# Three-layer macaron block: register load, copy order and DVE operations of the expert stages, routing of the last lot, and scaling in the attention are changed

## The edit

- On PE the load of the expert number into a register moves from the start of `down` (after the transpose and its waits) to behind `up`.
- On ACT the copy of the next tile's transposed rows comes before the relu of this tile, except in the tiles that share the experts with attention steps.
- On DVE the scaling of rows (`scale`, `xn`) becomes an operation with two tensor sources, the second one broadcast, and the copy of the bias becomes a maximum of the tile with itself.
- The routing of the last lot is dealt out over four places in each of tiles 7 to 13; most waits for an operation's own result now stand one place later. POOL stores the six tiles of that lot in a row behind the scatter of tile 8, and scatters otherwise follow tile by tile.
- The two drains of POOL in the attention go; the stores of the other lots come at the end of a step and begin at step 43.
- The mean and epsilon of the sums of squares go from an operation of DVE into the scale and bias of ACT's logarithm.
- The scratch write of 352 columns is 480 columns after scatters and the last lot's stores, and is left out after the last two scatters.

The diff, cut to its core (the routing of the last lot is cut where it only goes on in the same way):

```diff
 PLACE_AT = {42: 0, 54: 1, 59: 2}
-STORE_AT = {45: (0,), 46: (1, 2), 49: (3,), 50: (4,), 52: (5, 6), 53: (7, 8), 54: (9, 10), 55: (11, 12), 56: (13, 14), 57: (15, 16),
-            58: (17, 18), 59: (19,), 60: (20, 21), 61: (22, 23), 62: (24, 25)}
+STORE_AT = {43 + j: (j,) for j in range(12)} | {55: (12, 13), 56: (14, 15), 57: (16,), 58: (17, 18), 59: (19,),
+                                                60: (20, 21), 61: (22, 23), 62: (24, 25)}
...
 FIRST_ROWS = 3
-DRAIN_AT = (45, 55)
 PAUSE = 352
-LAST_STORES = {9: 2, 10: 2, 11: 1, 12: 1}
-CATCH_UP = (15, 18, 21, 24)
+LONG_PAUSE = 480
+STORES_BEHIND = 8
...
 DRAIN_SECOND = {2: (66, 67), 3: (68,)}
-LAST = {"norm": 3, "inverse": 5, "logits": 5, "hot": 6, "seen": 7, "rank": 9, "place": 8,
-        "ends": 9, "gaps": 10, "experts": 11, "offsets": 12}
+LAST = {"norm": 3, "inverse": 6, "logits": 4, "rank": 9}
...
-            def pause():
+            def pause(columns=PAUSE):
...
                     pool.wait_ge(paused, pauses[0])
-                nc.gpsimd.memset(Unread[:], 0.0).then_inc(paused, 1)
+                nc.gpsimd.memset(Unread[:, 0:columns], 0.0).then_inc(paused, 1)
...
             def gather(t):
...
                     bounds_check=N_EXP * CAP - 1, oob_is_err=False).then_inc(lot_out[i], 16)
-                pause()
+                pause(LONG_PAUSE if i == LAST_LOT else PAUSE)
             def scatter(t):
...
                     bounds_check=N_TILES * P - 1, oob_is_err=False).then_inc(ring_moved[t % R_X2], 16)
-                pause()
+                if t < S_TILES - 2:
+                    pause(LONG_PAUSE)
             def fetch(j):
...
             def step(n):
-                if n in DRAIN_AT:
-                    nc.gpsimd.drain()
-                for k, j in enumerate(STORE_AT.get(n, ())):
-                    pool.wait_ge(exp_ready, 2 * n + k)
-                    place([i for i, (a, b) in enumerate(ROUTE_LOTS) if a <= j < b][0], j)
...
                     lot_layernorm(N_LOT + 1 + POOL_NORM_AT[n])
+                for k, j in enumerate(STORE_AT.get(n, ())):
+                    pool.wait_ge(exp_ready, 2 * n + k)
+                    place([i for i, (a, b) in enumerate(ROUTE_LOTS) if a <= j < b][0], j)
...
             nc.gpsimd.drain()
-            last = list(range(*ROUTE_LOTS[LAST_LOT]))
-            owed = []
...
                     lot_logits(LAST_LOT)
-                owed.append(t)
-                pool.wait_ge(y_ready, S_TILES + t + 1)
-                for _ in range(LAST_STORES.get(t, 0)):
-                    place(LAST_LOT, last.pop(0))
-                for _ in range(0 if t in LAST_STORES else 2 if t in CATCH_UP else 1):
-                    scatter(owed.pop(0))
+                scatter(t)
+                if t == STORES_BEHIND:
+                    for j in range(*ROUTE_LOTS[LAST_LOT]):
+                        place(LAST_LOT, j)
...
-                def down(t):
+                def down(t, e):
                     n = K0 + t
-                    e = pe.value_load(tile_expert(k, t), min_val=0, max_val=N_EXP - 1)
...
                             step(n)
-                        if t == LAST["rank"]:
-                            rank(len(ROUTE_LOTS) - 1)
...
                         up(t)
+                    if t >= 1:
+                        e = pe.value_load(tile_expert(k, t - 1), min_val=0, max_val=N_EXP - 1)
+                    if k and t == LAST["rank"]:
+                        rank(LAST_LOT)
...
                     if t >= 1:
-                        down(t - 1)
+                        down(t - 1, e)
...
                                 step(n)
-                            if t == LAST["inverse"]:
-                                inverse_deviation(N_LOT + len(ROUTE_LOTS))
+                        first = not tail(K0 + t) and not (k and t in DRAIN_SECOND)
+                        if first and t + 1 < S_TILES:
+                            x_evacuate(t + 1)
                         relu(t)
-                        if t + 1 < S_TILES:
+                        if k and t == LAST["inverse"]:
+                            inverse_deviation(N_LOT + len(ROUTE_LOTS))
+                        if not first and t + 1 < S_TILES:
...
                     act.wait_ge(rn_ready, b - 1)
-                nc.scalar.activation(Rr[:, u], Ss[:, u], ACT.Ln).then_inc(ln_ready, 1)
+                nc.scalar.activation(Rr[:, u], Ss[:, u], ACT.Ln, scale=1.0 / HD, bias=Eps[:, 0:1]).then_inc(ln_ready, 1)
...
                         dve.wait_ge(xsT_ps, n - 1)
-                    ts_(Xr[:, n % 2, :], xs[:, u, 0:P], xs[:, u, P:P + 1], xs[:, u, P + 1:P + 2],
-                        ALU.mult, ALU.add).then_inc(xr_ready, 1)
+                    nc.vector.scalar_tensor_tensor(out=Xr[:, n % 2, :], in0=xs[:, u, 0:P], scalar=xs[:, u, P:P + 1],
+                                                   in1=xs[:, u, P + 1:P + 2].to_broadcast([P, P]),
+                                                   op0=ALU.mult, op1=ALU.add).then_inc(xr_ready, 1)
                 def load(t):
...
                         dve.wait_ge(hB_ready, relus(n - 1))
-                    nc.vector.tensor_copy(Bs[:, n % 2, :], B1T[:, ds(e * FC, FC)]).then_inc(bs_ready, 1)
+                    tt_(Bs[:, n % 2, :], B1T[:, ds(e * FC, FC)], B1T[:, ds(e * FC, FC)], ALU.max).then_inc(bs_ready, 1)
...
                         relu(t)
+                    if k:
+                        last_lot(t, 0)
...
                         scale(t + 2)
+                    if k:
+                        last_lot(t, 1)
...
                         load(t + 1)
+                    if k:
+                        last_lot(t, 2)
...
                             step(n)
-                        last_lot(t)
+                        last_lot(t, 3)
...
                 for j in range(SEQ_TILES * b, SEQ_TILES * (b + 1)):
-                    last = ts_(XN[:, j % (2 * SEQ_TILES), :], X[:, j, :], Mean[:, j:j + 1], Rstd[:, j:j + 1],
-                               ALU.subtract, ALU.mult)
+                    last = nc.vector.scalar_tensor_tensor(out=XN[:, j % (2 * SEQ_TILES), :], in0=X[:, j, :], scalar=Mean[:, j:j + 1],
+                                                          in1=Rstd[:, j:j + 1].to_broadcast([P, P]),
+                                                          op0=ALU.subtract, op1=ALU.mult)
...
             def sums(b):
...
                 nc.vector.tensor_reduce(Ss[:, u], Sq[:, u].rearrange("p q t (h d) -> p (q t h) d", d=HD),
-                                        AX, ALU.add).then_inc(ss_sum, 1)
-                dve.wait_ge(ss_sum, b + 1)
-                ts_(Ss[:, u], Ss[:, u], 1.0 / HD, EPS, ALU.mult, ALU.add).then_inc(ss_ready, 1)
+                                        AX, ALU.add).then_inc(ss_ready, 1)
             def normalise(b):
...
-            def last_lot(t):
-                i = len(ROUTE_LOTS) - 1
+            def last_lot(t, place):
+                i = LAST_LOT
                 r = slice(*ROUTE_LOTS[i])
-                if t == LAST["hot"]:
+                tiles = slice(FULL, S_TILES)
+                shape, wide = [P, r.stop - r.start, N_EXP], [P, S_TILES - FULL, N_EXP]
+                ranks = Rank[:].unsqueeze(1).to_broadcast(shape)
+                largest = Mx[:, r].unsqueeze(2).to_broadcast(shape)
+                rank = PS[:, rank_bank(i), 0:2 * N_EXP]
+                shift = P.bit_length() - 1
+                def settled():
+                    dve.wait_ge(step_done, links[0])
+                def mark(ins):
+                    links[0] += 1
+                    ins.then_inc(step_done, 1)
+                if (t, place) == (7, 0):
                     dve.wait_ge(lg_ready, len(POOL_LOGITS_AT) + 1)
-                    one_hot(r)
-                if t == LAST["seen"]:
-                    pick(r)
-                    lot_seen(i)
-                if t == LAST["place"]:
-                    lot_take(i)
-                    lot_place(i)
-                if t == LAST["ends"]:
-                    rest_ends()
-                if t == LAST["gaps"]:
-                    rest_gaps()
-                if t == LAST["experts"]:
-                    rest_experts()
-                if t == LAST["offsets"]:
-                    rest_offsets()
+                    mark(nc.vector.tensor_reduce(Mx[:, r], Lg[:, r], AX, ALU.max))
+                if (t, place) == (7, 1):
+                    settled()
+                    mark(tt_(Hot[:, r], Lg[:, r], largest, ALU.is_ge))
+                if (t, place) == (7, 2):
+                    settled()
+                    mark(tt_(Lg[:, r], Hot[:, r], ranks, ALU.mult))
+                if (t, place) == (7, 3):
+                    settled()
+                    mark(nc.vector.tensor_reduce(Mx[:, r], Lg[:, r], AX, ALU.max))
...
+                if (t, place) == (9, 0):
+                    dve.wait_ge(*filled("rank", i))
+                    tt_(SentI[:], rank[:, N_EXP:2 * N_EXP], Region[:], ALU.add).then_inc(sent_ready, 1)
```

(109 more changed lines are left out.)

## What the kernel has to compute

```python
def _L0_ffn_ref(x, Wr, br, W1, b1, W2, b2):          # D_MODEL, D_FF, N_EXP = (128, 512, 8)
    logits = xf @ Wr.T + br
    expert_idx = jnp.argmax(logits, axis=-1)
    h = jax.nn.relu(jnp.einsum('td,efd->etf', xf, W1) + b1[:, None, :])
    y = jnp.einsum('etf,edf->etd', h, W2) + b2[:, None, :]
    out = y[expert_idx, jnp.arange(xf.shape[0])]
def rms(t):
    var = jnp.mean(t * t, axis=-1, keepdims=True) + EPS
    return g_rms * (t * jax.lax.rsqrt(var))
q, k = (rms(q), rms(k)); q, k = (rope(q), rope(k))
scores = jnp.einsum('bhtd,bhsd->bhts', qh, kh) * scale + 1.0
y = jnp.einsum('bhts,bhsd->bhtd', jax.nn.softmax(scores, axis=-1), vh)
# the whole
x = x + 0.5 * ffn(_layernorm(x))
x = x + attn(_layernorm(x)) @ wproj.T
x = x + 0.5 * ffn(_layernorm(x))
```

## The kernel as it stood

| what | value |
|---|---|
| runs | 511.74, 515.87, 524.14 us; median 515.87 us |
| profiled execution | 518.13 us, span 516.3 us |
| busy, share of the span | PE 87%, DVE 76%, ACT 67%, POOL 69%, weight load of PE 64% |
| chain that ended last, by engine | PE 53%, DVE 16%, issue 13%, ACT 8%, POOL 8% |
| 200 to 300 us (attention), busy of 100 us | PE 92.24, DVE 89.83, ACT 90.87, POOL 76.69; granted clock 1.00 |
| 380 to 400 us (attention), busy of 20 us | PE 16.49, DVE 14.34, ACT 13.97, POOL 14.31; clock 0.84 |
| 440 to 460 us (experts again), busy of 20 us | PE 16.95, DVE 16.08, ACT 11.15, POOL 13.59; clock 1.00 |

### Profiler output for the unedited kernel

How to read it: one execution, slowest core, us unless ns; L and a number is a source line. 1 busy time by engine, 2 the same in 40 slices (tenths; PEclk the granted TensorE clock), 3 DMA queues, 4 the chain that set the end, 5 groups by cost and what they waited for, 6 DMA issues and landing times.

```text
span 516.3 us, 14070 instructions
## 1 busy us (share of the span) xinstructions
PE 448.2 (87%) x4108; PEld 328.0 (64%) x4108; DVE 394.8 (76%) x1052; ACT 346.8 (67%) x782; POOL 354.7 (69%) x581
## 2 busy tenths in 40 slices
PE   8979899979887899999999998979988788799894
PEld 5338799759664555556655555646554477688794
DVE  5776577869786898998989899976786566876672
ACT  4325467666655898998998988875676655465561
POOL 8037667899957788698785746648766436768665
PEclk9897999998998999999999999995897999999998
DMA  7962324242110000000000000000011121232200
GB/s 199 273 230 48 86 58 128 75 156 52 28 28 10 19 18 14 12 8 17 10 8 4 3 2 3 3 13 18 19 39 34 48 74 44 74 81 73 52 29 6
DMA packets 28650, 27.03 MB, mean 52 GB/s; under 512 B 5684, under 2 KB 25947, under 8 KB 28018
## 3 DMA queue, kind: packets, MB, share of 16 engines
q1 hardware_dynamic: 24034, 17.65, 11.6%
q0 software_dynamic: 4544, 8.49, 6.1%
HBM read 16.56 MB, written 12.71 MB: 57 GB/s over the span
## 4 chain that ended last, share of the span: by engine, by line
PE 53%; DVE 16%; issue 13%; ACT 8%; POOL 8%; another core or an unknown queue 1%; ACTq 0%; DVEq 0%; POOLq 0%; DMA 0%; SPq 0%
PE PS L884 12%; PE PS L867 10%; PE PS L1007 8%; DVE Smax L1749 7%; PE PS L960 5%; PE PS L983 5%; PE PS L942 4%; ACT Pt L1221 2%; PE PS L926 2%; DVE St L1378 2%; PE PS L1037 2%; POOL Unread L602 2%; POOL Pt L609 2%; ACT QkT L1128 2%; POOL XX L639 2%
## 5 line engine op out<-in xcount | busy, mean ns | idle before, releaser
L1749 DVE TENSOR_REDUCE Smax<-PS 128x4 f32<-128x1024 f32 x128 | 155.8, 1223 | 33.2 <-PE PS L960 27.2
L1221 ACT ACTIVATE Pt<-PS 128x1024 f32<-128x1024 f32 x128 | 126.4, 1024 | 21.6 <-PE PS L983 17.0
L884 PE MATMUL PS<-W,HsT 128*128 x624 | 89.6, 288 | 13.2 <-DVE AtCol L1649 5.6
L1169 ACT ACTIVATE HsT<-PS,Bs 128x128 f32<-128x128 f32 x168 | 52.0, 366 | 66.5 <-PE PS L867 52.7
L867 PE MATMUL PS<-XsT,Ws 128*128 128x128 f32 x624 | 89.1, 288 | 6.6 <-ACT XsT L1128 5.8
L884 PEld LDWEIGHTS PS<-W,HsT 128*128 128x128 f32 x624 | 78.0, 196 | 23.4 <-issue 22.8
L867 PEld LDWEIGHTS PS<-XsT,Ws 128*128 128x128 f32 x624 | 79.7, 199 | 12.1 <-ACT XsT L1128 7.5
L1007 PE MATMUL PS<-Pt,Vg 128*32 128x256 f32 x1024 | 73.5, 408 | 0.0
L1638 DVE TENSOR_SCALAR HsT<-PS,Bs 128x128 f32<-128x128 f32 x144 | 43.7, 349 | 29.2 <-PE PS L867 23.4
L960 PE MATMUL PS<-QkT 24*128 24x256 f32 x512 | 61.8, 315 | 4.4 <-ACT Pt L1221 2.4
L609 POOL DMA_INDIRECT Pt<-rows,TokI x39 | 40.6, 1042 | 35.6 <-DVE TokI L1596 19.0
(11 more groups left out here) (228 smaller groups left out, 753.3 us busy)
## 6 DMA issues: line engine op xcount, KB each, us to landing
AtCol<-slots SPq DMA_DIRECT2D x39, 65.5 KB, 1.8
rows<-XX SPq DMA_DIRECT2D x8, 288.0 KB, 4.2
XX<-x SPq DMA_DIRECT2D x8, 256.0 KB, 5.0
W<-w1T SPq DMA_DIRECT2D x2, 1024.0 KB, 6.2
W<-w2T SPq DMA_DIRECT2D x2, 1024.0 KB, 9.3
mid<-mid_second SPq DMA_DIRECT2D x1, 1472.0 KB
mid<-Ys SPq DMA_DIRECT2D x16, 64.0 KB
QkT<-NmaxT SPq DMA_DIRECT2D x64, 4.0 KB
```

Source lines behind the costliest of these rows:

```text
L884: last = nc.tensor.matmul(PS[:, y_bank(n), 0:P], HsT[:, n % 2, c, :], W2[:, ds(e * D_FF + c * P, P)], start=(c == 0), stop=(c == FC - 1))
L1169: last = nc.scalar.activation(HsT[:, n % 2, c, :], PS[:, h_bank(n) + c // 2, (c % 2) * P:(c % 2 + 1) * P], ACT.Relu, bias=Bs[:, n % 2, c:c ...
L1221: nc.scalar.activation(Pt[:, m % 2, 2 * pair:2 * pair + 2, :, :].rearrange("p h c t -> p (h c t)"), PS[:, score_bank(m, pair):score_bank(m ...
L1749: nc.vector.tensor_reduce(Smax[:, b % 2, :, at:at + 33:32].rearrange("p t h -> p h t"), PS[:, max_bank(m, pair):max_bank(m, pair) + 2, :]. ...
```

## Forecast, written ahead of the run

TensorE was taken to bound both expert stages, with idle gaps to close. Second stage 7.5 us, first 4.5 and attention 1.5 sum to 13.5 us, about 502.5 us; it said 503 us, range 494 to 513.

## Timing with the edit

The edit saved 2.6% of the run time.

The kernel after takes 500.03 us (median; 497.13 to 504.28) against 518.1 us (511.74 to 527.44) for the kernel before, timed beside it: a ratio of 0.9738 with a 95% interval of [0.9676, 0.9801]. Some executions run several us longer at a lower granted clock; medians here take in all runs, ratios leave those out. The profiled executions have spans of 516.3 and 497.5 us, 18.8 us apart. Three marks of the traces split this: the first exponential of the attention starts at 159.06 us before and 154.18 after (4.9 us), the 64 attention steps take 246.4 and 242.1 us from the first exponential to that of the last step (4.3 us), and from there to the end it is 110.8 and 101.2 us (9.6 us). These are single executions: in six other profiles with the attention as it is after the change, the 64 steps take 243.3 to 248.9 us.

A forecast was written before the change was run, and what follows sets the result against it.

The forecast's parts named there:

- TensorE's gap is the register load: Second expert stage, between transpose and `down`: most of a 0.22 us gap goes, part of 7.5 us counted for the stage.
- VectorE's lighter operations: Expert tiles: scaling 547 to about 300 ns, bias copy 313 to 100, 0.4 us a tile; most of 5.0 us waits go.
- the row copy: First expert stage: copy before the relu cuts idle time ahead of `up`, within the 4.5 us counted there.
- the attention, 1.5 us counted: Attention: sixteen small VectorE operations go, no more than 3 us together; with the drains, 1.5 us counted.
- nothing to gain from GpSimd and little from the last lot in the second expert stage: GpSimd's stores and scatters have slack, cost nothing; last lot no longer stops VectorE for results, 0.18 us a piece.
- the 4.5 us that the prediction counted for the first expert stage: First expert stage: half of 9.3 us of TensorE's remaining idle time goes, the rest partly being the stage's start.
- The rival of the prediction: GpSimd's six stores and longer scratch writes delay scatters and tile 19's fetch; near 528 us; slower by over 2%: 0.05.

## Looking back

### Why the time fell, and where the prediction was right and wrong

The main cause is the set of edits outside the tile: GpSimd's drains, stores, scatters and scratch writes, and the routing of the last lot. With all three edits of the tile undone in the kernel after (the row copy, the register load, and VectorE's two-source operations), it still took 502.9 us against 516.22 us for the kernel before, a ratio of 0.9751 [0.9677, 0.9826]; the whole change has 0.9738 [0.9676, 0.9801]. So these edits are enough for nearly all of the gain; what the tile edits add to it is not settled. Nor is it known what the three tile edits would give without the others, as they were not tried together in the kernel before. Undone one at a time, the pieces of the change gave medians of 499.98 to 503.95 us and ratios of 0.9697 to 0.9761, with intervals that all overlap that of the whole change, so what follows leans on the traces and not on these times.

**The total held, in part by luck.** The prediction gave 503 us, from 494 to 513, and 500.03 us was measured, but by causes that were for the most part not those forecast. Of its 13.5 us it put 12 down to the tiles of the two expert stages and 1.5 to the attention, and it held that GpSimd's stores and scatters would cost nothing.

**Step that failed: TensorE's gap is the register load.** The prediction read a gap of 0.22 us between the transpose and `down` as the load of the expert number and expected it to go. With that load alone put back the kernel took 502.79 us, `up` still started as little as 1.89 us behind `up`, and the "issue" time ahead of `down` went from 6.8 only to 7.8 us. The shortest turn before, 2.04 us, was the loop from `up` over ScalarE's relu (0.63 us) and row copy (0.28 us) to the next `up`. TensorE's own 17 matmuls of a tile take 1.90 us, one every 0.11 us, and with the copy ahead of the relu that is the shortest turn. So TensorE was close to the bound of the tile, as the prediction said, but the gap was ScalarE's. Its busy time hid this, since the ends of matmuls are modelled: at 492.11 us of the trace before, the transpose is shown as busy for 0.27 us, up to the start of `down` at 492.37.

The chain that the prediction read the 0.22 us from has a longer gap at the same place in the next turn:

```profile
445.48 0.11 PE PS L856
445.59 0.22 issue
...
447.85 0.11 PE PS L856
447.96 1.73 issue
```

Such long waits, more than the short gap of each tile, make the difference of the second stage; they are taken up below.

**Step that failed: VectorE's lighter operations.** They became nearly as light as forecast, 547 to 353 ns and 313 to 163 ns where 300 and 100 ns had been estimated, and no time followed that can be seen: with both put back the kernel took 499.98 us; with them alone in the kernel before it took 517.72 us against 516.22 us, which is not settled (507.57 to 520.06 us). The Trainium skill (SBUF — State Buffer, Who interferes with whom) says that `copy` and `tensor_scalar` can enter modes that contend with GpSimd for a shared pair of ports, and that `tensor_tensor`, which the bias maximum is, has no such mode, though with both inputs in SBUF it contends with GpSimd's reads. The durations here agree with it: in the trace before, the scaling takes 0.34 us at 478.80 us, with GpSimd idle, and 0.63 us at 483.26 us, beside GpSimd's indirect DMA and scratch write. The time does not follow, so VectorE had slack in the loop that sets the tile.

**Step that was of the right kind, but small: the row copy.** The prediction counted it in the first stage only, as half of the idle time ahead of `up`. It does set the shortest turn, but a shorter turn is mostly spent waiting elsewhere: put alone into the kernel before it gave 512.75 us, a ratio of 0.991 [0.9861, 0.9959]; put back alone in the kernel after, the kernel took 503.27 us (501.07 to 509.04), a difference that is not settled.

**Step that was mis-sized: the attention, 1.5 us counted.** The sixteen small operations of the sums saved nothing that can be seen: up to step 47 the traces before and after are 181.31 and 181.35 us long. What counted was GpSimd's drain, which the prediction had in this term. Before, a drain at the start of step 45 held GpSimd for 6.67 us, a store and the statistics of a lot came behind it, ScalarE waited 2.1 us for these, and TensorE for ScalarE: step 47 took 5.56 us instead of 3.70. Without the drain's 6.67 us the statistics would have been done at about 338.9 us instead of 345.55, and ScalarE asked for them at 343.5, so by this estimate from the trace the drain alone made the wait. With drains and stores put back together, the drain of 6.66 us and the same waits came back, and the kernel took 503.95 us; the drain was not put back by itself.

The clock adds to it. Its lower level (0.50 of full, 1.2 of 2.4 GHz) comes in this stretch in every kernel: from step 48 and for 17 to 38 us in the four profiles with the drains and the old order of stores, from step 50 or 51 and for 7 to 20 us in the seven without; shorter stretches follow in both groups. So the stop makes it come earlier and, for the most part, last longer; it is not the only thing that brings it. From step 47 to the last step, the four took 64.8 to 70.6 us (mean 67.7) and the seven 60.8 to 64.3 us (mean 63.0): 4.7 us.

**Step that failed: nothing to gain from GpSimd and little from the last lot in the second expert stage.** This stage went from 93.8 to 84.5 us, and with none of the tile edits it is at 85.7 us. Over all profiles it took 92.7 to 95.0 us in the three kernels with the old last lot, order of stores and scatters and scratch writes, and 82.5 to 86.7 us in the other eight; the 82.5 us is of a kernel with the same code in this stage as the one with 84.5, so differences of 2 us are not settled. Three pieces can be read tile by tile between the kernel before and the one without tile edits. Tile 6 fell from 4.13 to 2.04 us: before, ScalarE waited 2.4 us ahead of the relu for GpSimd's statistics of the last lot, and with the old last lot and order of stores and scatters put back it takes 4.15 us again. The wait, from those of 425 to 431 us before:

```profile
ACT LnVar L1133 <- POOL Var L666: 2.4, 1, 2.4
```

Tiles 9 to 14, where the last lot is routed, fell from 18.2 to 15.1 us. Tiles 20 to 30 fell from 27.5 to 22.8 us; they have no routing left, only GpSimd's scatters, whose order and scratch writes are new.

**What stays open, and where the traces point.** With the old last lot and order of stores and scatters put back and the tile edits in place, the stage took 86.7 us, so the 4.7 us of tiles 20 to 30 do not come back by that order (25.3 us there, 24.4 after). Either the tile edits cover for the old order, or it is the one edit to this stage that every kernel with the short stage keeps: the scratch write behind a scatter of 480 columns instead of 352. The traces point to the scratch write. It sets the pace of GpSimd's indirect DMAs where they run in a row, 1.54 us with 352 columns and 1.65 us with 480. A row of them in the kernel before, and VectorE's wait at its end:

```profile
473.58 0.97 POOL L631 DMA_INDIRECT out<-AtCol  x1 [0.35 <-issue]
475.12 0.97 POOL L631 DMA_INDIRECT out<-AtCol  x1 [0.17 <-issue]
476.67 0.97 POOL L631 DMA_INDIRECT out<-AtCol  x1 [0.17 <-issue]
477.63 0.41 POOL L602 MEMSET Unread<- 128x352 f32 x1
478.07 0.29 DVE L1649 SCALAR_TENSOR_TENSOR AtCol<-PS,AtCol 128x128 f32<-128x128 f32 x1 [1.30 <-PE PS L884]
```

In the kernel before there are five such rows, of three or four DMAs, and each has a wait of VectorE of 1.3 to 1.9 us behind it or at its end; the gap of 1.73 us above is one of them. With 480 columns and the old order put back, two rows of twelve DMAs pass without such a wait, here from the second:

```profile
464.62 0.97 POOL L631 DMA_INDIRECT out<-AtCol  x1 [0.17 <-DVE AtCol L1653]
465.58 0.51 POOL L602 MEMSET Unread<- 128x480 f32 x1
466.26 0.97 POOL L631 DMA_INDIRECT out<-AtCol  x1 [0.16 <-issue]
```

So do rows of seventeen and eight with the tile edits undone. In all eight kernels with 480 columns one wait of over 0.9 us is left beside such a row (1.06 us). That is a match of traces and not a test: the length of the write was not tried by itself, no trace shows why the engines wait, and with one tile edit in the kernel before some rows at 1.54 us pass without a wait.

The 4.9 us up to the first exponential are open as well, and with them the 4.5 us that the prediction counted for the first expert stage: with all three tile edits off this stage took 105.6 us from the first row copy to the last, after 106.1, before 110.2, and with one edit in the kernel before 105.0 and 106.0. So the tile edits do not show in it; the profile before has stretches at the lower clock at its beginning, and the stage scattered from 101.9 to 110.2 us over all profiles.

**The rival of the prediction** was that six stores in a row would delay the scatters and the fetch of tile 19 and give back all of the gain, to end near 528 us (giving back 13.5 us would end at 516). Tiles 15 to 19 took 11.2 us after and 10.6 before: it cost 0.6 us in these profiles. The longer scratch writes stood in the prediction only as this risk; in the traces they go with the kernels that gained.

### What to carry to other kernels

Read the period of a loop from the starts of one instruction per turn, on the engine that is taken for the bound, and ask which loop through the engines has that length, before a busy share or an "issue" gap is taken for the bound: matmul ends are modelled and can cover a wait. An engine off the critical path can hold it by the order of its queue: a drain of 6.67 us ahead of statistics that another engine needs stopped four engines here. Where an engine's wait is put down to another engine, look for what stood in its own queue: the drain shows under its own line of the kernel, while the row of the wait names an exponential. Undo edits in groups as well as one by one: single undos of this bundle moved the median by 0 to 4 us, which added up to less than the whole and was not settled for any of them.

### What the runs showed of the hardware

TensorE's lower clock made the attention's steps about 5.5 to 5.8 us long instead of 3.6 to 3.8, and a stop of about 2 us was followed by 20 us (before) and 37 us (with drains and old stores put back) of it, so there the clock cost more than the stop; after the change a wait of 1.2 us was followed by 10 us. A drain on GpSimd in the middle of the attention took 6.67 us, and a second one 2.97 us. An operation of VectorE on a tile of 128x4 took 313 to 373 ns as a copy and 163 ns as a maximum of the tile with itself, beside a busy GpSimd.
